# Routed experts: the turned one-hot tile from TensorE transposes, or from queue places spread over slots by DMA

## The chip, the cores and the metric

The kernel runs on one core of one Trainium2 chip. The metric is the device time of one execution in microseconds (us). The kernel before takes 484.24 us (median of 3 runs, 482.52 to 484.94).

## What is computed

A decoder of two layers over 2 x 256 tokens of width 128. Each layer has self-attention, cross-attention and a mixture of experts, each followed by a layer norm. The change touches only the last part, the second mixture of experts (64 experts, 6 of them for each of the 512 tokens, at most 64 places per expert). Cut to that part, with x as 512 rows of 128:

```python
scores = softmax(xf @ gate_w.T)                       # 512 x 64
_, idx = top_k(scores + gate_b, 6)
weights = take_along_axis(scores, idx, axis=1)
# sorted by expert: se = expert, pos = place in the expert's queue, tok = token
xb = zeros((64, 64, 128)).at[se, pos].set(xf[tok], mode='drop')
h = silu(einsum('ecd,eid->eci', xb, w1)) * einsum('ecd,eid->eci', xb, w3)   # i = 88
yb = einsum('eci,edi->ecd', h, w2)
contrib = yb[se, minimum(pos, 63)]
wf = weights.reshape(-1)[order] * (pos < 64)
y = zeros_like(xf).at[tok].add(contrib * wf[:, None])
z = silu(xf @ ws1.T) * (xf @ ws3.T) @ ws2.T           # shared expert
x = layernorm(x + y + z)
```

## The kernel before, in words

Every engine has a program of its own, and semaphores order them. Up to the last mixture of experts nothing changes. That mixture runs so:

- Routing. VectorE (DVE) forms the choice `SEL` (token on the partition, expert in the row), the weights `WT` (the score where chosen, else 0) and, from a count on TensorE, `QS`, the place of the token in the expert's queue (1, 2, ...; 0 where not chosen). L1788 to L1815.
- One-hot. DVE compares `QS` with the 64 slot numbers and writes `PH` in half precision: 8 instructions, each 8 slots wide (L1823). TensorE (PE) gathers the tokens with it (L1101, 64 matmuls of 512 columns in 8 groups), and ScalarE (ACT) copies each group from PSUM to `XBT` (L1387).
- Pair loop. The 64 experts are taken as `PAIRS` = 32 pairs by `run_pairs`: the first four and the last few pairs are written out, the others are a hardware loop of four pairs a turn. `t` is the pair, `r` = t modulo 4 its slot of the weight ring (`RING` = 4), `p` = r modulo 2 its half of double buffers.
- In step t, PE does in this order: (a) L1116, four transposes of `PW`, the weighted one-hot of pair t, into PSUM; (b) L1122, the hidden products of pair t, from `w13r` and `XBT`, after a wait for the pair's weights (`ring_full[r]`); (c) L1132, the output product of pair t-1 from `HG` and `w2r`; (d) L1138, the sum of pair t-2: four matmuls with `PM` (the turned weighted one-hot) and `YS`, adding into one PSUM bank. Each float32 matmul or weight load appears twice in the trace, each transpose once.
- In step t, ACT copies the transposes to `PM` (L1396), does silu to `GG` (L1400) and copies the output of pair t-1 to `YS` (L1406). DVE first makes `PW` for pair t+1 (`weights`, L1830, a product of `PH` and `WT`) and then `HG` (L1844).
- Weights of a pair come by two transfers of SyncE's queue (SP): `w13r` (176 KB, L461) and `w2r` (88 KB, L463, on 88 partitions). Those of the first four pairs are loaded long before; those of pair t are issued when the output product of pair t-4 is done (`e1.y`), since they take its slot.
- After pair 31, DVE adds the residual (L1850) and does the last norm, and SP stores the result.

Of the kernel before, what the change touches and what calls it, by code (L numbers as in the profile page):

```python
# [14 lines left out]
P = 128  # L15
# [30 lines left out]
C_ALL = C_LT + E0 * E0  # L46
# [5 lines left out]
def shape_constants():  # L52
    p = np.arange(P)
    c = np.zeros((P, C_ALL), np.float32)
    c[:, C_ID:C_ID + P] = np.eye(P)
    c[:, C_KM:C_KM + 4] = p[:, None] % 32 // DH == np.arange(4)
    slope = np.float32(2.0 ** -0.5 * (2.0 ** -0.5) ** np.arange(H))
    heads = [8 * (i // 4) + i % 4 + 4 * k for i in range(PAIRS_A) for k in range(2)]
    c[:, C_SL:C_SL + 2 * H] = np.repeat(slope[heads], 2)
    c[:, C_QS] = -np.float32(DH ** -0.5) / slope[p // DH]  # L60
    j = np.arange(P)
    near = np.where(j[None] <= p[:, None], j[None] - p[:, None], 1e34)
    c[:, C_REL:C_REL + BLK] = np.concatenate([near, j[None] - p[:, None] - P, near], 1)
# [4 lines left out]
    c[:, C_LT:C_ALL] = (np.arange(E0)[None] < np.arange(E0)[:, None]).reshape(1, E0 * E0)  # L68
    g = np.zeros((P, G_ALL), np.float16)
    g[:, G_CUM:G_CUM + P] = p[:, None] <= j[None]  # L70
    g[:, G_ONE:G_ONE + 512] = 1
    g[:, G_ID:G_ID + P] = np.eye(P)
    g[:, G_SLOT:G_SLOT + E1 * CAP] = np.arange(E1 * CAP)[None] // E1 + 1
    return c, g


def decoder(nc, x, ctx, mask_x0, mask_x1, consts, halfs, cols, rows, gate_rows, lora, w_a0, w_x0, wq_t_x0, wo_x0, null_kv,
            gate0, w_e0, w_a1, w_x1, w_out, gate1, w13_e1, w2_e1, ws13, ws2, out):
    with ExitStack() as stack:
# [45 lines left out]
        C = sb("C", [P, 8, P])  # L125
# [108 lines left out]
        PW = sb("PW", [P, 2, NT, 2 * CAP])  # L234
# [142 lines left out]
        def known(t):  # L377
            return isinstance(t, int)
# [13 lines left out]
        class e1:  # L392
# [14 lines left out]
            pw = sem("e1_pw")  # L407
            pw_t = sem("e1_pw_t")
# [13 lines left out]
        def _(sp):  # L422
# [30 lines left out]

            for r in range(RING):
                sp.wait_ge(ring_full[r], X0_FULL)
                sp.dma_start(w13r[:, r], w13_e1[r]).then_inc(ring_full[r], 16)
                sp.dma_start(w2r[:, r], w2_e1[r]).then_inc(ring_full[r], 16)
            with sp.Fori(1, PAIRS // RING) as i:
                for r in range(RING):
                    sp.wait_ge(e1.y, RING * i + r - RING + 1)  # L460
                    sp.dma_start(w13r[:, r], w13_e1[ds(RING * i + r, 1)].rearrange("a p k d -> (a p) k d")  # L461
                                 ).then_inc(ring_full[r], 16)
                    sp.dma_start(w2r[:, r], w2_e1[ds(RING * i + r, 1)].rearrange("a p k d -> (a p) k d")  # L463
                                 ).then_inc(ring_full[r], 16)
# [102 lines left out]
        def _(pe):  # L567
# [525 lines left out]
            pe.wait_ge(e1.parts, 2)  # L1093
            for g in range(8):
# [12 lines left out]
            def pair(t, r):  # L1107
# [38 lines left out]
        def _(act):  # L1146
            act.dma_start(C[:], ctx.rearrange("(t p) d -> p t d", p=P)).then_inc(ld.ctx, 16)
# [236 lines left out]
            nc.scalar.activation(ZG[:], ps[0:F1, 0:2, :], ACT.Silu).then_inc(e1.z_silu, 1)  # L1384
            for g in range(8):
# [26 lines left out]
        def _(dve):  # L1412
# [239 lines left out]
            def route(b):  # L1652
# [8 lines left out]
                                             cs[:, C_LT:C_ALL].unsqueeze(1).broadcast_to([P, 2, E0 * E0]), ALU.mult))  # L1661
# [164 lines left out]
            def weights(t, p):  # L1826

                if not known(t) or t >= 2:
                    dve.wait_ge(e1.pw_t, t - 1)
                nc.vector.tensor_tensor(PW[:, p].rearrange("p t (e s) -> p t e s", e=2),  # L1830
                                        PH[:, :, :, ds(2 * t, 2)].rearrange("p t s e -> p t e s"),
                                        WT[:, :, ds(2 * t, 2)].unsqueeze(3).broadcast_to([P, NT, 2, CAP]),
                                        ALU.mult).then_inc(e1.pw, 1)
# [12 lines left out]
            dve.wait_ge(e1.onehot, 8)  # L1846
            weights(0, 0)
            run_pairs(dve, pair, ahead=1)
# [68 lines left out]
```

## Time and profile before

| | |
|---|---|
| median of 3 runs | 484.24 us (482.52 to 484.94) |
| the profiled execution | 478.7 us, of which the span of instructions is 476.9 us |
| PE busy | 437.4 us, 92% of the span |
| DVE, ACT, GpSimd busy | 265.0, 264.1 and 129.1 us |
| routing of the last experts | about 362 to 372.5 us of the span |
| gather | 374.5 to 389.6 us |
| pair loop | 389.6 to 470.1 us |
| last norm and store | 470.1 to 476.9 us |

The profiled execution is 5.5 us (1.1%) under the median of the runs. All times of steps below are counted in the profiled execution, and a difference found there is put onto the median. PE, the matmuls, and PEld, the weight loads, are one engine seen twice; a matmul's duration in the timeline overlaps the next one's, so the pace of PE is read from the distance between starts.

### The profile page before, as it was taken

How to read it: one execution, taken by the hardware profiler on the slowest of the kernel's cores; microseconds unless marked ns; L12 is line 12 of the kernel's file. 1: busy time of each engine (PE TensorE's matmuls, PEld its weight loads, DVE VectorE, ACT ScalarE, POOL GpSimd, SP SyncE). 2: the span in 40 equal slices, each digit the busy share in tenths (PEclk: the TensorE clock that was granted, in tenths of full speed). 3: DMA queues.
4: the chain of work that ended last, by engine and by line, in shares of the span. 5: the costliest groups of instructions: out<-in, count | busy, mean ns of one | idle time of the engine just before them, and what ended most of it. 6: DMA issues, size and time to landing. Idle time of an engine off the chain costs nothing.

```text
span 476.9 us, 10149 instructions
## 1 busy us (share of the span) xinstructions
PE 437.4 (92%) x3526; PEld 313.5 (66%) x3526; DVE 265.0 (56%) x885; ACT 264.1 (55%) x673; POOL 129.1 (27%) x170
## 2 busy tenths in 40 slices
PE   5999998799999999999989799999977889999994
PEld 3766665556656665566979576766643458889983
DVE  1357645665555628575475547475635935455542
ACT  2268875466575737464253677688752364444441
POOL 4000012887878757970130100110000000000000
PEclk9999999899999999999999899999997999999999
DMA  8920000100101030000000000000000003333320
GB/s 266 357 86 2 1 1 18 33 19 19 34 18 33 18 108 2 1 0 1 2 0 1 2 3 2 2 1 2 1 3 0 1 2 116 113 113 108 101 86 22
DMA packets 15228, 20.23 MB, mean 42 GB/s; under 512 B 2163, under 2 KB 14027, under 8 KB 14931
## 3 DMA queue, kind: packets, MB, share of 16 engines
q1 hardware_dynamic: 14147, 19.18, 12.9%
q10 hardware_dynamic: 1040, 0.52, 0.4%
q8 instruction: 24, 0.39, 0.3%
q14 instruction: 17, 0.14, 0.1%
HBM read 19.43 MB, written 0.26 MB: 41 GB/s over the span
## 4 chain that ended last, share of the span: by engine, by line
PE 77%; DVE 8%; ACT 6%; POOL 4%; issue 3%; DMA 1%; POOLq 0%; SPq 0%; DVEq 0%; ACTq 0%
PE ps L1138 7%; PE ps L615 6%; PE ps L603 6%; PE ps L752 5%; PE ps L638 5%; PE ps L778 5%; PE ps L766 5%; PE ps L1122 4%; POOL region L527 3%; PE ps L740 3%; PE ps L1116 3%; PE ps L1101 3%; PE ps L917 3%; PE ps L1132 2%; PE ps L906 2%
## 5 line engine op out<-in xcount | busy, mean ns | idle before, releaser
L527 POOL TENSOR_SCALAR region<-region,XI 128x512 f32<-128x512 f32 x60 | 93.4, 1568 | 20.7 <-DVE XI L1572 20.7
L493 POOL TENSOR_TENSOR rstd<-ve,mhalf 128x2 f32<-128x2 f32 (+1 forms) x17 | 13.0, 765 | 306.6 <-DVE ve L1426 306.6
L1562 DVE CUSTOM_DVE_ANT_0 region<-ps,negpad,SN 128x512 f32<-128x512 f32 x64 | 46.4, 748 | 27.4 <-PE ps L752 27.4
L1162 ACT ACTIVATE region<-region,NM 128x128 f32<-128x128 f32 (+1 forms) x128 | 47.7, 449 | 7.1 <-DVE NM L1461 4.1
L1172 ACT COPY region<-ps 128x384 f32<-128x384 f32 (+1 forms) x96 | 38.2, 450 | 19.8 <-PE ps L615 19.6
L1237 ACT ACTIVATE region<-region,XM 128x513 f32<-128x513 f32 x64 | 45.7, 719 | 2.4 <-DVE XM L1562 2.4
L766 PEld LDWEIGHTS ps<-cs,region 128*128 128x128 f32 x256 | 29.3, 144 | 20.2 <-POOL region L527 11.6
L766 PE MATMUL ps<-cs,region 128*128 128x128 f32 x256 | 34.8, 280 | 6.9 <-POOL region L527 3.0
L615 PE MATMUL ps<-cs,region 128*128 128x128 f32 x256 | 40.2, 292 | 0.3 <-ACT region L1172 0.2
L1396 ACT COPY e0w<-ps 128x512 f32<-128x512 f32 x32 | 18.8, 586 | 37.8 <-PE ps L1116 37.8
L615 PEld LDWEIGHTS ps<-cs,region 128*128 128x128 f32 x256 | 28.5, 146 | 14.0 <-issue 8.8
L1138 PE MATMUL ps<-YS,e0w 128*128 128x128 f32 x256 | 36.8, 287 | 0.0
L1830 DVE TENSOR_TENSOR PW<-region,negpad 128x512 f32 (+1 forms) x32 | 33.5, 1051 | 1.8 <-issue 1.8
L1138 PEld LDWEIGHTS ps<-YS,e0w 128*128 128x128 f32 x256 | 30.9, 191 | 5.3 <-issue 5.3
L603 PE MATMUL ps<-region,QT 32*128 32x128 f32 (+1 forms) x256 | 32.1, 374 | 0.6 <-ACT QT L1208 0.6
L1844 DVE TENSOR_TENSOR HG<-GG,ps 88x128 f32<-88x128 f32 x32 | 9.1, 283 | 42.0 <-PE ps L1132 22.6
L752 PE MATMUL ps<-region 64*128 64x512 f32 x128 | 31.8, 615 | 0.0
L778 PE MATMUL ps<-region 128*64 128x256 f32 x256 | 31.2, 385 | 0.0
L1453 DVE CUSTOM_DVE_ANT_0 region<-ps,cs 128x128 f32<-128x128 f32 x64 | 19.1, 354 | 18.0 <-PE ps L603 17.8
L1453 DVE CUSTOM_DVE_ANT_0 region<-ps,negrel 128x128 f32<-128x128 f32 x64 | 19.1, 354 | 12.7 <-PE ps L603 12.5
L1584 DVE COPY region<-ps 128x512 f32<-128x512 f32 x32 | 22.0, 688 | 7.1 <-PE ps L766 6.9
L638 PE MATMUL ps<-region,VM 128*36 128x64 f32 (+2 forms) x384 | 25.0, 267 | 0.0
(231 smaller groups left out, 799.0 us busy)
## 6 DMA issues: line engine op xcount, KB each, us to landing
w13r<-in_w_e SPq DMA_DIRECT2D x32, 176.0 KB
x0ring<-in_w_x SPq DMA_DIRECT2D x16, 192.0 KB
w2r<-in_w_e SPq DMA_DIRECT2D x32, 88.0 KB
e0w<-in_w_e SPq DMA_DIRECT2D x1, 2048.0 KB
hs<-in_halfs SPq DMA_DIRECT2D x1, 1024.0 KB
C<-in_ctx ACTq DMA_DIRECT2D x1, 512.0 KB, 4.2
region<-in_wq_t_x SPq DMA_DIRECT2D x1, 512.0 KB, 5.3
wo_all<-in_wo_x SPq DMA_DIRECT2D x1, 512.0 KB, 6.1
```

Source lines behind the costliest of these rows:

```text
L527: last = nc.gpsimd.tensor_scalar(SR[:, v % HR, q, 0:S2], SR[:, v % HR, q, 0:S2], XI[:, v % HR, q:q + 1], None, ALU.mult)
L603: last = nc.tensor.matmul(ps[:, bank + k, q * P:q * P + (q + 1) * P], QT[rows, b * T + q * P:b * T + (q + 1) * P], keys[rows, r, b * T:b * ...
L615: last = nc.tensor.transpose(ps[:, PT_BANK + k, j * P:(j + 1) * P], SRA[:, g % RING_A, k, j * P:(j + 1) * P], ident)
L638: last = nc.tensor.matmul(ps[64 * k:64 * k + VW, O_BANK, pair * T + span.start:pair * T + span.stop], v[:, 2 * pair + k, :], PTA[:, g % RI ...
L752: nc.tensor.matmul(ps[:, S_BANK + 2 * k + q, :], QC[rows, u % 2, q * P:(q + 1) * P], KC[rows, u % 2, :], start=True, stop=True).then_inc(x ...
L766: last = nc.tensor.transpose(ps[:, T_BANK + half, (kt % 2) * T + q * P:(kt % 2) * T + (q + 1) * P], SR[:, v % HR, q, kt * P:(kt + 1) * P], ...
L778: last = nc.tensor.matmul(ps[XD * k:XD * k + XD, XO_BANK, (u % 2) * T:(u % 2 + 1) * T], VC[:, u % 3, kt, k * XD:(k + 1) * XD], TR[(2 * u + ...
L1138: last = nc.tensor.matmul(ps[:, O_BANK, k * P:(k + 1) * P], PM[:, (r - 2) % RING, k * P:(k + 1) * P], YS[:, p, :], start=False, stop=False ...
L1162: last = nc.scalar.activation(probs, ps[:, 2 * (g % 2) + k, cols] if stage == A1 else probs, ACT.Exp, bias=NM[:, g % RING_A, 2 * k + q:2 * ...
L1172: nc.scalar.copy(PTA[:, g % RING_A, k, 0:w], ps[:, PT_BANK + k, 0:w]).then_inc(att.flip_act, 1)
L1237: last = nc.scalar.activation(SR[:, v % HR, q, :], SR[:, v % HR, q, :], ACT.Exp, bias=XM[:, v % HR, q:q + 1], scale=-1.0, accum_out=XS[:, ...
L1562: last = nc.vector.tensor_tensor_reduce(out=SR[:, v % HR, q, 0:S2], in0=ps[:, 2 * k + q, :], in1=negpad[:, b, :], scale=1.0, scalar=SN[:, ...
```

## The change

PE no longer turns a `PW` per pair. After the routing PE turns the weights `WT` (four float32 transposes) and the places `QS` (four half-precision matmuls with the identity) once; ACT copies both into one tile `QWT`, one row of 3,072 bytes per expert: 512 places in half precision, then 512 weights in float32. SP stores it to DRAM (`queue_weight_rows`) and waits for that. For each pair SP then issues two more transfers: each reads one expert's row and writes it to all 64 partitions of that expert (0 to 63, or 64 to 127) of the ring tile `QW[r]`. DVE makes `PM` from it in one instruction: where the place equals the partition's slot number (a new constant column `C_PLACE`), the weight, else 0. `ring_full[r]` now counts all four transfers of a pair, and PE waits for all four before the hidden product of the pair. `PW` and ACT's copy L1396 are gone. Buffers of earlier stages serve as `QW`.

```diff
+            def load_rows(t, r):
+                for k in range(2):
+                    sp.dma_start(QW[r][k * CAP:(k + 1) * CAP, :],
+                                 queue_weight_rows[ds(2 * t + k, 1), :].broadcast_to([CAP, ROW])).then_inc(ring_full[r], 16)
+
             for r in range(RING):
                 sp.wait_ge(ring_full[r], X0_FULL)
-                sp.dma_start(w13r[:, r], w13_e1[r]).then_inc(ring_full[r], 16)
-                sp.dma_start(w2r[:, r], w2_e1[r]).then_inc(ring_full[r], 16)
+                load_weights(r, r)
+            sp.wait_ge(e1.rows, 2)
+            sp.dma_start(queue_weight_rows[:, :], QWT[:]).then_inc(e1.rows_stored, 16)
+            sp.wait_ge(e1.rows_stored, 16)
+            for r in range(RING):
+                load_rows(r, r)
             with sp.Fori(1, PAIRS // RING) as i:
                 for r in range(RING):
                     sp.wait_ge(e1.y, RING * i + r - RING + 1)
...
+                    load_weights(RING * i + r, r)
+                    sp.wait_ge(e1.pm, RING * i + r - RING + 1)
+                    load_rows(RING * i + r, r)
...
             pe.wait_ge(e1.parts, 2)
+            pe.wait_ge(e1.queue, 1)
+            for t in range(NT):
+                nc.tensor.transpose(ps[0:E1, Y_BANK, t * P:(t + 1) * P], WT[:, t, :], ident)
+                last = nc.tensor.matmul(ps[0:E1, PT_BANK, t * P:(t + 1) * P], QS[:, t, :], ident16, start=True, stop=True)
+            last.then_inc(e1.rows_ps, 1)
...
                 if not known(t) or t < PAIRS:
-                    pe.wait_ge(e1.pw, t + 1)
-                    if not known(t) or t >= 2:
-                        pe.wait_ge(e1.pm, t - 1)
-                    for k in range(NT):
-                        last = nc.tensor.transpose(ps[:, p, k * P:(k + 1) * P], PW[:, p, k, :], ident)
-                    last.then_inc(e1.pw_t, 1)
                     if not known(t) or t >= 2:
                         pe.wait_ge(e1.hg, t - 1)
-                    pe.wait_ge(ring_full[r], X0_FULL + (((t - r) * (32 // RING) + 32) if not known(t) else 32 * (t // RING + 1)))
+                    pe.wait_ge(ring_full[r], X0_FULL + (((t - r) * (64 // RING) + 64) if not known(t) else 64 * (t // RING + 1)))
...
                     pe.wait_ge(e1.ys, t - 1)
+                    pe.wait_ge(e1.pm, t - 1)
...
+            act.wait_ge(e1.rows_ps, 1)
+            nc.scalar.copy(QWT[:, 0:HALF].bitcast(F16), ps[0:E1, PT_BANK, :]).then_inc(e1.rows, 1)
+            nc.scalar.copy(QWT[:, HALF:ROW], ps[0:E1, Y_BANK, :]).then_inc(e1.rows, 1)
...
-                    act.wait_ge(e1.pw_t, t + 1)
-                    if not known(t) or t >= 4:
-                        act.wait_ge(e1.added, t - 3)
-                    nc.scalar.copy(PM[:, r, :], ps[:, p, :]).then_inc(e1.pm, 1)
...
-                if not known(t) or t < PAIRS - 1:
-                    weights(t + 1, 1 - p)
...
+                    if not known(t) or t >= 4:
+                        dve.wait_ge(e1.added, t - 3)
+                    dve.wait_ge(ring_full[r], X0_FULL + (((t - r) * (64 // RING) + 64) if not known(t) else 64 * (t // RING + 1)))
+                    nc.vector.scalar_tensor_tensor(PM[:, r, :], QW[r][:, 0:HALF].bitcast(F16), cs[:, C_PLACE:C_PLACE + 1],
+                                                   QW[r][:, HALF:ROW], ALU.is_equal, ALU.mult).then_inc(e1.pm, 1)
```

## Rows read from the trace of the kernel before

**Rows 1.** The page: busy time, then the granted clock in 40 slices of 11.9 us.

```profile
PE 437.4 (92%) x3526; PEld 313.5 (66%) x3526; DVE 265.0 (56%) x885; ACT 264.1 (55%) x673; POOL 129.1 (27%) x170
...
PEclk9999999899999999999999899999997999999999
```

**Rows 2.** The chain that ended last, in the loop: start, duration (us), what.

```profile
412.77 0.44 PE ps L1116 x4
413.20 0.60 PE ps L1122 x8
413.81 0.37 PE ps L1132 x4
414.18 1.09 PE ps L1138 x8
```

**Rows 3.** Stretches, columns: us, busy (count) of PE, PEld, DVE, ACT, POOL, clock, DMA share, GB/s.

```profile
440.00:450.00 10.00, 10.00 (x99) 9.04 (x98) 5.26 (x9) 4.50 (x12) 0.00 (x0) 1.00 0.38 108
```

**Rows 4.** Groups by line in the loop: busy us, mean ns, idle before and its releaser.

```profile
L1830 DVE TENSOR_TENSOR PW<-region,negpad 128x512 f32 (+1 forms) x30 | 31.6, 1052 | 1.8 <-issue 1.8
L1396 ACT COPY e0w<-ps 128x512 f32<-128x512 f32 x32 | 18.8, 586 | 37.8 <-PE ps L1116 37.8
L1844 DVE TENSOR_TENSOR HG<-GG,ps 88x128 f32<-88x128 f32 x32 | 9.1, 283 | 42.0 <-PE ps L1132 22.6 <-ACT GG L1400 15.2 <-PE ps L1122 4.2
```

**Rows 5.** Line 1733, a product of the kind that DVE will do per pair, 512 elements.

```profile
L1733 DVE SCALAR_TENSOR_TENSOR negrel<-mask_words,negrel x1: 683/683/683, 255.5 to 255.5; 128x512 f32<-128x512 uint8 x1
```

**Rows 6.** Timeline of the loop: SP's two issues of a pair.

```profile
411.87 0.33 SPq L461 DMA_DIRECT2D w13r<-in_w_e  x1
...
412.38 0.32 SPq L463 DMA_DIRECT2D w2r<-in_w_e  x1
```

**Rows 7.** Stretches (as Rows 3) after the issue at 411.87: the first bytes and the last.

```profile
412.50:412.75 0.25, 0.25 (x5) 0.25 (x4) 0.25 (x1) 0.00 (x0) 0.00 (x0) 1.00 0.00 0
412.75:413.00 0.25, 0.25 (x5) 0.25 (x3) 0.25 (x1) 0.00 (x0) 0.00 (x0) 1.00 0.54 96
...
414.00:414.25 0.25, 0.25 (x5) 0.15 (x2) 0.04 (x1) 0.14 (x2) 0.00 (x0) 1.00 0.06 16
```

**Rows 8.** Stretches while the first four pairs' weights queue up behind one another.

```profile
172.50:173.00 0.50, 0.50 (x7) 0.50 (x6) 0.00 (x0) 0.00 (x0) 0.50 (x1) 1.00 0.97 300
173.00:173.50 0.50, 0.50 (x7) 0.50 (x6) 0.00 (x0) 0.00 (x0) 0.41 (x3) 1.00 1.01 349
173.50:174.00 0.50, 0.50 (x7) 0.38 (x5) 0.00 (x0) 0.00 (x0) 0.00 (x0) 1.00 0.96 305
```

**Rows 9.** Stretches of the opening loads, the broadcast ones from 10 us on.

```profile
8.00:9.00 1.00, 0.33 (x1) 0.36 (x2) 0.00 (x0) 0.53 (x1) 0.00 (x0) 1.00 1.06 422
...
10.00:11.00 1.00, 1.00 (x5) 0.82 (x4) 1.00 (x3) 0.24 (x1) 0.00 (x0) 1.00 1.04 334
11.00:12.00 1.00, 1.00 (x7) 0.78 (x8) 0.63 (x2) 0.60 (x2) 0.00 (x0) 1.00 1.12 159
12.00:13.00 1.00, 1.00 (x10) 0.82 (x9) 0.00 (x0) 0.00 (x0) 0.00 (x0) 1.00 1.08 74
```

**Rows 10.** The page's DMA issues: size, and us from issue to landing.

```profile
out<-X SPq DMA_DIRECT2D x2, 128.0 KB, 1.9
```

**Rows 11.** Timeline from the gather's last copy to the first output product.

```profile
388.54 1.01 ACT L1387 COPY region<-ps 128x512 f32<-128x512 f32 x1 [0.69 <-PE ps L1101]
...
390.10 0.77 PE L1122 MATMUL ps<-region,w13r 128*88 128x64 f32 x8
...
391.84 0.44 PE L1132 MATMUL ps<-w2r,HG 88*64 88x128 f32 x4
```

**Rows 12.** Timeline: the first weight load issued in the loop, and the last pair's hidden product.

```profile
392.46 0.35 SPq L461 DMA_DIRECT2D w13r<-in_w_e  x1
...
465.50 0.77 PE L1122 MATMUL ps<-region,w13r 128*88 x8
```

More of the change, by code:

```diff
@@ L45 @@
 C_ID, C_KM, C_SL, C_QS, C_REL, C_SUM, C_NH, C_HALF, C_LT = 0, 128, 132, 164, 165, 549, 677, 805, 807
-C_ALL = C_LT + E0 * E0
+C_PLACE = C_LT + E0 * E0
+C_ALL = C_PLACE + 1
 G_CUM, G_ONE, G_ID, G_SLOT = 0, 128, 640, 768
@@ L67, in shape_constants @@
     c[:, C_HALF:C_HALF + 2] = p[:, None] // XD == np.arange(2)
-    c[:, C_LT:C_ALL] = (np.arange(E0)[None] < np.arange(E0)[:, None]).reshape(1, E0 * E0)
+    c[:, C_PLACE] = p % CAP + 1
+    c[:, C_LT:C_PLACE] = (np.arange(E0)[None] < np.arange(E0)[:, None]).reshape(1, E0 * E0)
     g = np.zeros((P, G_ALL), np.float16)
@@ L124, in decoder @@
         XTP = sb("XTP", [P, B, PAD])
-        C = sb("C", [P, 8, P])
+        C_flat = sb("C", [P, 8 * P])
+        C = C_flat[:].rearrange("p (t d) -> p t d", t=8)
         CN = sb("CN", [P, 8, P])
@@ L233, in decoder @@
         HG = sb("HG", [F1, 2, 2 * CAP])
-        PW = sb("PW", [P, 2, NT, 2 * CAP])
+        HALF, ROW = N // 2, N // 2 + N
+        QWT = sb("QWT", [E1, ROW])
+        queue_weight_rows = nc.dram_tensor("queue_weight_rows", (E1, ROW), F32)
+        rows_in = sb("rows_in", [P, ROW])
+        QW = tuple(a[:, first:first + ROW]
+                   for a, first in ((C_flat, 0), (CNT, 0), (region2, 4096), (rows_in, 0)))
         YS = sb("YS", [P, 2, P])
@@ L406, in decoder @@
             z_mult = sem("e1_z_mult")
-            pw = sem("e1_pw")
-            pw_t = sem("e1_pw_t")
+            rows_ps = sem("e1_rows_ps")
+            rows = sem("e1_rows")
+            rows_stored = sem("e1_rows_stored")
             pm = sem("e1_pm")
@@ L452, in _, with load_weights @@
                 sp.dma_start(x0ring[:, u % WRING], w_x0[u % XC]).then_inc(ring_full[u % WRING], 16)
+            def load_weights(t, r):
+                if known(t):
+                    pair_13, pair_2 = w13_e1[t], w2_e1[t]
+                else:
+                    pair_13 = w13_e1[ds(t, 1)].rearrange("a p k d -> (a p) k d")
+                    pair_2 = w2_e1[ds(t, 1)].rearrange("a p k d -> (a p) k d")
+                sp.dma_start(w13r[:, r], pair_13).then_inc(ring_full[r], 16)
+                sp.dma_start(w2r[:, r], pair_2).then_inc(ring_full[r], 16)
+            def load_rows(t, r):
+                for k in range(2):
+                    sp.dma_start(QW[r][k * CAP:(k + 1) * CAP, :],
+                                 queue_weight_rows[ds(2 * t + k, 1), :].broadcast_to([CAP, ROW])).then_inc(ring_full[r], 16)
             for r in range(RING):
                 sp.wait_ge(ring_full[r], X0_FULL)
-                sp.dma_start(w13r[:, r], w13_e1[r]).then_inc(ring_full[r], 16)
-                sp.dma_start(w2r[:, r], w2_e1[r]).then_inc(ring_full[r], 16)
+                load_weights(r, r)
[4 more added lines that the diff above has]
+                load_rows(r, r)
             with sp.Fori(1, PAIRS // RING) as i:
@@ L460, in _ @@
                     sp.wait_ge(e1.y, RING * i + r - RING + 1)
[L461 to L464, printed above, removed]
+                    load_weights(RING * i + r, r)
+                    sp.wait_ge(e1.pm, RING * i + r - RING + 1)
+                    load_rows(RING * i + r, r)
             tiles_out = out.rearrange("(t p) d -> p t d", p=P)
@@ L1146, in _ @@
         def _(act):
-            act.dma_start(C[:], ctx.rearrange("(t p) d -> p t d", p=P)).then_inc(ld.ctx, 16)
+            act.dma_start(C, ctx.rearrange("(t p) d -> p t d", p=P)).then_inc(ld.ctx, 16)
             nc.scalar.preload_act_table(ACT.Exp)
@@ L1660, in route @@
                 then(nc.vector.tensor_tensor(eq.rearrange("p t a b -> p t (a b)"), eq.rearrange("p t a b -> p t (a b)"),
-                                             cs[:, C_LT:C_ALL].unsqueeze(1).broadcast_to([P, 2, E0 * E0]), ALU.mult))
+                                             cs[:, C_LT:C_PLACE].unsqueeze(1).broadcast_to([P, 2, E0 * E0]), ALU.mult))
                 then(nc.vector.tensor_tensor(gt, gt, eq, ALU.add))
@@ L1825, in _ @@
                                         ALU.is_equal).then_inc(e1.onehot, 1)
[L1826 to L1833, printed above, removed]
             def pair(t, r):
                 p = r % 2
-                if not known(t) or t < PAIRS - 1:
-                    weights(t + 1, 1 - p)
                 if not known(t) or t < PAIRS:
@@ L1845, in pair @@
                                             ALU.mult).then_inc(e1.hg, 1)
-            dve.wait_ge(e1.onehot, 8)
-            weights(0, 0)
-            run_pairs(dve, pair, ahead=1)
+                    if not known(t) or t >= 4:
[3 more added lines that the diff above has]
+                                                   QW[r][:, HALF:ROW], ALU.is_equal, ALU.mult).then_inc(e1.pm, 1)
+            run_pairs(dve, pair)
             dve.wait_ge(e1.added, PAIRS)
```

## Prediction, made before the changed kernel was built or run

> **What bounds the kernel now.** I read the page first: PE is busy 92% of the span, at the full granted clock in all but a few slices [rows 1]. The chain of waits says the same of the pair loop: it is PE from end to end, four pieces a pair, 0.44 us for the transposes, 0.60 for the hidden products, 0.37 for the output product, 1.09 for the sum, together 2.50 us [rows 2]. In the stretches of the loop PE has no idle time, the clock is 1.00, and the DMA engines are busy 0.38 of the time with 108 GB/s [rows 3]. So what each pair costs is PE's work, and ACT, DVE and DMA have room. The question is what is the bound when 0.44 us of PE work go and 384 KB of DMA work come.
>
> **What leaves the loop.** Of PE, the transposes: 2.50 - 0.44 = 2.06 us a pair, the least that the loop can take. Of ACT, the copy of 586 ns; of DVE, the product of 1052 ns [rows 4]. DVE gets one scalar_tensor_tensor over 512 elements; the nearest row is one of 683 ns [rows 5]. DVE then does 0.68 + 0.28 [rows 4] = 0.97 us a pair, under half of 2.06, so it costs nothing; without that cover (a pair in which the rows come late) it would add its 0.7 us once. The new waits of DVE (on the sum of pair t-4, and on `ring_full`, for which PE has waited already) hold up only the next pair's `HG`, which PE needs a whole step later. PE's wait for `pm` stands before the sum of pair t-2, two steps after that tile can be made. No cost.
>
> **Ahead of the loop.** PE gets eight small instructions, which lie on the path, since the gather behind them is PE's. Priced at the transposes' 0.44 us per four [rows 2] they take 0.9 us at most, nothing at least if they ran in the wait for the first one-hot; I take 0.8. ACT's two copies (586 ns each for 512 elements, [rows 4]) end before its first gather copy. The store of 192 KB takes about as long as the output store of 128 KB, 1.9 us [rows 10], and with eight row transfers behind it at the rate found below (0.5 MB/us at best, 0.2 at worst, so 3 to 8 us) the first four pairs' rows are there at 387 us or so, before the loop asks at 390.4: hidden, with 3 us to spare. The loop's head gains: the first hidden product waited from 389.55 (end of the last copy) to 390.10 for transposes, and then silu stood behind ACT's copy; the output product of pair 0 came at 391.84 [rows 11]. Without both it follows 0.8 us sooner. Head and gather cancel, and pair 0's output is at 391.84 as before.
>
> **The DMA of a pair.** Before: 176 + 88 = 264 KB (270 kB, decimal). After: two times 64 copies of 3,072 bytes more, 393 kB, together 663 kB. The price has two parts.
> The weights' part from the stretch where four pairs' loads stand in a queue, the engines busy 0.96 to 1.01: 300, 349 and 305 GB/s, mean 318 [rows 8]. 270 / 318 = 0.85 us a pair.
> The rows' part has no row of its own: no transfer before writes one half of the partitions with a row repeated. Lower bound: loads of whole tensors, 422 GB/s [rows 9], 0.93 us. The nearest rows are the loads that also repeat one DRAM row over partitions (`row`, `grow`, two masks, 561 kB by their sizes); by the order of the queue and the sizes ahead of them they fill the stretch 10 to 13 us, where the engines are fully busy (1.04 to 1.12) and move 334, 159 and 74 GB/s [rows 9]: 567 kB in 3 us, 189 GB/s, so 2.08 us a pair. Upper bound: the two worse slices alone, (159 + 74) / 2 = 117 GB/s, 3.4 us. I take 2.0, beside the mean of those loads, since one of them is made of 288-byte pieces. D = 0.85 + 2.0 = 2.85 us of DMA a pair, between 1.8 and 4.2.
>
> What the trace doesn't show is why copies of one row should be slower. Here the Trainium skill has a mechanism. SBUF — State Buffer, "Door 1: The DMA port swizzle", says that partitions 0 to 63 lie on only eight of the sixteen ports, and gives 196 GB/s for such a transfer of 1 MiB against 328 for all partitions. Each row transfer here is of that kind. By that rule the rows take 393 / 196 = 2.0 us, an estimate, and the sum would be the one above; by the whole-tensor rate of the trace it would be the first rival's. The nearest thing here, the 88-partition `w2r`, doesn't decide it.
>
> **SP's queue.** Two issues stand 0.51 us apart [rows 6]. Four a pair, with two waits at some 0.05 us, an estimate, take 4 x 0.51 + 0.1 = 2.15 us, just over PE's 2.06 and under D.
>
> **Latency of the ring.** The first bytes come 0.9 us after the issue, and the weights are in 2.2 us after it [rows 6, 7]. The two row transfers follow the weights' by 1.0 and 1.5 us at issue. From the output product of pair t-4 to the hidden product of pair t there are, at 2.06 a step, 3 x 2.06 - 1.1 (hidden and output product of step t-3) - 0.2 = 4.9 us; 0.9 + D + 0.3 = 4.05 fits. So what matters is not the latency but D against 2.06 (PE), 2.15 (SP) and 2.50 (now).
>
> **The sum.** With D the largest, the DMA engines never rest from the first load of the loop on. It is issued at 392.46 [rows 12]; first bytes 0.9 later, 393.4; 28 pairs x 2.85 = 79.8, so 473.2; 0.3 us to the semaphore: 473.5. Pair 31's hidden product, now at 465.50 [rows 12], can start then, 8.0 us later than before, and what follows it is unchanged. The profiled execution (478.7, 5.5 under the median) would go to 486.7, the median from 484.24 to **492 us**. The break-even is D = (465.5 - 0.3 - 393.4) / 28 = 2.56 us: below it the kernel gains.
> PE then waits 0.8 us in each pair. In the opening, where PE is idle for whole microseconds, the granted clock stays 1.00 [rows 9], so I add nothing for it.
>
> **Rivals.**
> (1) Rows at the full rate, faster. D = 1.8, and SP's 2.15 is the bound, or PE's 2.06. From pair 2 to pair 31 are 29 steps: 29 x (2.50 - 2.15) = 10.2 less, with 2.06 12.8 less. Some loss from two limits so near each other: 2.2, 8.7 less. 471.5 to 476, say 475 us. For it: the first of the broadcast slices moved 334 GB/s, so repeating a row is not slow in itself [rows 9]; 2,048 bytes to all 128 partitions. Against: the two slices after it, and that each of the new transfers reaches half the partitions. It decides from rows above 393 / (2.2 - 0.85) = 291 GB/s. Chance 0.29.
> (2) D at the break-even. The two halves go to different partitions, and if some DMA engines run ahead by one transfer they overlap: rows at 1.6 to 1.75 us, D 2.45 to 2.6. 481 to 486, near no change. Chance 0.15.
> (3) The repeated read is itself slow, as in the slices of 159 and 74 GB/s: D = 0.85 + 3.4 = 4.25, 28 x 1.4 = 39 more than forecast, up to 531 us. Against: the first slice, and the slices last only 2 us. Its milder form, rows at 2.6 us, gives 509. Chance 0.08.
> That the change doesn't do what it says (the load of rows not ready for the first pairs, since the store takes far longer than 1.9 us) would cost a stall of some us once; that lies within the range.
>
> **How the numbers follow.** Forecast, DMA-bound at D 2.65 to 3.1, 486.5 to 499 us: 0.48. The rivals: 0.29, 0.15, 0.08. The range must take in rival 1, which holds 0.29, and the forecast's own: 472 to 502 leaves out most of rival 3 and the edges of the others. The measurement can tell about 0.5%, 2.4 us. Faster by more: rival 1 and a quarter of rival 2, 0.33. Same (481.8 to 486.7): 0.12. Slower: 0.55.
>
> **What the profile after would show.** In the loop the DMA share near 1.0 and some 230 GB/s; the hidden products waiting for DMA, PE's idle time 0.5 to 1.0 us a pair, and the distance between hidden products 2.6 to 3.1 us after the first few pairs, which run at 2.06 from the filled ring. SP's issues would come far apart, each after its wait. If rival 1 holds, SP's issues follow each other at 0.5 us without a break, the DMA share is 0.8, and over 290 GB/s move. DVE's new instruction should be 0.6 to 0.75 us; over 1.5 it would matter. The first pair's hidden product at 390.4; later than 391, and the store or the first rows were not hidden. I would be wrong if the two halves of a pair ran beside each other in the DMA engines, since I add them.

## The result and the profile after

The changed kernel takes **498.88 us** (median of 4 runs, 497.78 to 499.56) against 483.38 us for the kernel before in the same comparison; the ratio is 1.040, 95% interval 1.028 to 1.052. It is slower, on the side that was forecast and within the range of 472 to 502, but by 15.5 us where the forecast had 8. The profiled execution took 498.4 us, its span is 496.6 us.

The page of the changed kernel, busy time, the granted clock, and then what the DMA engines moved in the 40 slices:

```profile
PE 433.7 (87%) x3406; PEld 304.0 (61%) x3406; DVE 253.9 (51%) x885; ACT 246.5 (50%) x643; POOL 129.1 (26%) x170
...
PEclk9999999899999999999999999999979989999998
DMA  8910001001010210000000000000002499899980
```

PE has barely less work than in [rows 1] and 19.7 us more span. Seven of the last eight slices, which are the pair loop, now show the DMA engines busy for 0.8 of the time or more. Stretches of the loop, columns as in [rows 3]:

```profile
398.00:400.00 2.00, 0.26 (x3) 0.06 (x1) 0.15 (x1) 0.00 (x0) 0.00 (x0) 1.00 0.80 248
400.00:402.00 2.00, 1.80 (x13) 1.36 (x13) 0.00 (x0) 0.27 (x1) 0.00 (x0) 0.61 0.97 231
402.00:404.00 2.00, 2.00 (x12) 2.00 (x11) 0.96 (x2) 0.27 (x1) 0.00 (x0) 0.53 1.04 222
...
422.00:424.00 2.00, 2.00 (x11) 1.67 (x12) 0.94 (x2) 0.54 (x2) 0.00 (x0) 0.50 0.47 116
...
440.00:450.00 10.00, 7.22 (x66) 5.95 (x65) 3.38 (x8) 1.75 (x7) 0.00 (x0) 1.00 0.96 213
```

In 440 to 450 PE is busy 7.2 of 10 us, the DMA engines 0.96 of the time, and they move 213 GB/s; where [rows 3] had 0.38 and 108. A pair's 663 kB at 211 to 213 GB/s are 3.1 us, and that is the pace. The other four rows hold something that I had not expected and come back to below: twice in the loop the granted clock falls to about half.

The chain of waits around one pair (start, duration, what):

```profile
436.12 0.39 PE ps L1157 x4
...
436.68 0.34 SPq L469
...
437.21 0.32 SPq L470
...
437.72 0.48 SPq L474
...
438.20 0.05 issue
438.25 0.05 SPq L474
438.30 0.04 issue
438.33 0.03 SPq L474
438.36 0.03 issue
438.39 6.54 DMA region<-queue_weight_rows
444.94 0.26 issue
445.19 0.83 PE ps L1147 x8
```

The output product of one pair (L1157) frees the slot, SP starts the fourth of its transfers 1.9 us later, and that one takes 6.5 us to land, more than two pairs' time, while the loads of the pairs ahead are still on their way. Then PE's hidden product (L1147) can start. The issue rows are worth a look for later: each of SP's issues is led by 0.2 us of short pieces, and the row transfers hold SP for 0.48 us where the weights hold it for 0.34 and 0.32.

The timeline of the head and of the last pair, for [rows 11, 12]:

```profile
375.15 0.11 PEld L1122 LDWEIGHTS ps<-cs,negpad 128*64 128x64 f32 x1
...
376.68 0.24 PE L1123 MATMUL ps<-hs,QS 128*64 128x128 f16 x1
...
376.85 0.39 PE L1132 MATMUL ps<-region,XH 128*128 128x512 f16 x1
...
390.88 1.01 ACT L1416 COPY region<-ps 128x512 f32<-128x512 f32 x1 [0.69 <-PE ps L1132]
...
391.94 1.47 PE L1147 MATMUL ps<-region,w13r 128*88 128x64 f32 x16 [1.10 <-ACT region L1416]
...
393.53 0.44 PE L1157 MATMUL ps<-w2r,HG 88*64 88x128 f32 x4
...
394.17 0.36 SPq L469 DMA_DIRECT2D w13r<-in_w_e  x1
...
400.20 1.23 PE L1147 MATMUL ps<-region,w13r 128*88 x8 [1.94 <-DMA C<-queue_weight_rows]
...
485.06 0.85 PE L1147 MATMUL ps<-region,w13r 128*88 x8 [0.15 <-issue]
```

The last pair's hidden product starts at 485.06 instead of 465.50, 19.6 us later, and what follows it is as before. Of these, 1.7 us are there at the first output product (393.53 against 391.84) and 17.9 us come in the loop.

**How runs are compared below.** The loop starts at very different times in different profiles, from 387 to 398 us, because the granted clock sits at half for some microseconds in the stage ahead of it, in some executions longer than in others. So beside the times I give the loop's length in each profile, from the first hidden product to the last group of it (first and last start of one line): 75.9 us before, 93.8 us after.

```profile
L1147 PE MATMUL ps<-region,w13r x256: 219/242/355, 391.9 to 485.7; 128*88 x112, 128*88 128x64 f32 x16
```

| kernel | us, median | ratio to before (95%) | loop, us | GB/s in a 10 us stretch of the loop |
|---|---|---|---|---|
| changed | 498.9 | 1.040 (1.028 to 1.052) | 93.8 | 211 |
| full_repeat | 485.3 | 1.007 (1.001 to 1.012) | 76.3 | 270 |
| half_distinct | 493.5 | 1.026 (1.018 to 1.034) | 99.8 | 200 |
| full_distinct | 479.8 | 0.996 (0.990 to 1.001) | 72.9 | 281 to 295 |
| act_queue | 498.8 | 1.038 (1.029 to 1.046) | 93.5 | 217 |
| split_wait | 495.7 | none given | 88.4 | 225 |
| thin_rows | 487.4 | 1.017 (1.013 to 1.020) | 78.1 | 110 |
| thin_act | 470.2 | 0.986 (0.977 to 0.995) | 62.9 | 137 |
| half_weights | 486.2 | 1.016 (1.002 to 1.029) | 79.0 | 206 |
| interleaved | 482.8 | 0.996 (0.990 to 1.002) | 75.9 | 267 |
| interleaved_half | 479.4 | 0.987 (0.982 to 0.993) | 70.2 | 225 |
| interleaved_half_split | 471.4 | 0.989 (0.982 to 0.996) | 64.4 | 255 |
| interleaved_split | 472.8 | 0.979 (0.973 to 0.986) | 68.9 | 295 |

The ratios come from undisturbed runs alone, so they need not equal the quotient of the medians; the profiles of half_distinct, interleaved_half and interleaved_split fell in a run of the disturbed kind, and their loop lengths are upper ends.

### The profile page after: what moved, and what is told of

Read it like the earlier page. It is cut to its first block, busy times and chain, and to the rows that moved or that the text cites. A ratio compares the mean times of both kernels' runs of the same rounds, so it can differ in the third digit from the quotient of the medians.

```text
span 496.6 us, 10028 instructions
## 1 busy us (share of the span) xinstructions
PE 433.7 (87%) x3406; PEld 304.0 (61%) x3406; DVE 253.9 (51%) x885; ACT 246.5 (50%) x643; POOL 129.1 (26%) x170
## 4 chain that ended last, share of the span: by engine, by line
PE 63%; DMA 12%; DVE 8%; ACT 6%; issue 4%; POOL 4%; SPq 3%; POOLq 0%; DVEq 0%; ACTq 0%
PE ps L641 6%; PE ps L629 5%; PE ps L778 5%; PE ps L664 5%; PE ps L804 5%; PE ps L792 5%; DMA region<-queue_weight_rows 4%; DMA rows_in<-queue_weight_rows 3%; POOL region L553 3%; PE ps L766 3%; PE ps L1132 3%; PE ps L943 3%; PE ps L1147 2%; PE ps L932 2%; DMA C<-queue_weight_rows 2%
## 5 line engine op out<-in xcount | busy, mean ns | idle before, releaser
L1198 ACT COPY region<-ps 128x384 f32<-128x384 f32 (+1 forms) x96 | 38.2, 450 | 19.7 <-PE ps L641 19.6
L1147 PE MATMUL ps<-region,w13r 128*88 (+1 forms) x256 | 27.1, 251 | 23.8 <-DMA region<-queue_weight_rows 7.4
L1425 ACT ACTIVATE GG<-ps 88x128 f32<-88x128 f32 x32 | 8.7, 273 | 73.8 <-PE ps L1147 73.8
L792 PEld LDWEIGHTS ps<-cs,region 128*128 128x128 f32 x256 | 29.3, 144 | 20.2 <-POOL region L553 11.6
L1147 PEld LDWEIGHTS ps<-region,w13r 128*88 128x88 f32 x256 | 23.4, 162 | 29.0 <-issue 27.3
L1164 PE MATMUL ps<-YS,e0w 128*128 128x128 f32 x256 | 38.6, 297 | 0.0
L1164 PEld LDWEIGHTS ps<-YS,e0w 128*128 128x128 f32 x256 | 32.5, 199 | 5.6 <-issue 5.6
L1478 DVE CUSTOM_DVE_ANT_0 region<-ps,cs 128x128 f32<-128x128 f32 x64 | 19.1, 354 | 17.9 <-PE ps L629 17.7
```

The costliest lines, as they stand in the source:

```text
L792: last = nc.tensor.transpose(ps[:, T_BANK + half, (kt % 2) * T + q * P:(kt % 2) * T + (q + 1) * P], SR[:, v % HR, q, kt * P:(kt + 1) * P], ...
L1147: last = nc.tensor.matmul(ps[0:F1, 2 + p, k * CAP:(k + 1) * CAP], w13r[:, r, 2 * (k % 2) + k // 2, :], XBT[:, ds(2 * t + k % 2, 1), :].rea ...
L1164: last = nc.tensor.matmul(ps[:, O_BANK, k * P:(k + 1) * P], PM[:, (r - 2) % RING, k * P:(k + 1) * P], YS[:, p, :], start=False, stop=False ...
L1198: nc.scalar.copy(PTA[:, g % RING_A, k, 0:w], ps[:, PT_BANK + k, 0:w]).then_inc(att.flip_act, 1)
```

## The experiments

**Theory P** (from the prediction): the DMA engines are the bound, and the row transfers are slow because each reaches only 64 partitions. **Rival R**: they are slow because one DRAM row is read 64 times over. **Rival B**: neither, only bytes and the number of transfers count. The first three runs are the other cells of that square.

**full_repeat**: the same bytes and the same repeated source, but all partitions.

```diff
                 for k in range(2):
-                    sp.dma_start(QW[r][k * CAP:(k + 1) * CAP, :],
-                                 queue_weight_rows[ds(2 * t + k, 1), :].broadcast_to([CAP, ROW])).then_inc(ring_full[r], 16)
+                    sp.dma_start(QW[r][:, k * (ROW // 2):(k + 1) * (ROW // 2)],
+                                 queue_weight_rows[ds(2 * t + k, 1), 0:ROW // 2].broadcast_to([P, ROW // 2])
+                                 ).then_inc(ring_full[r], 16)
```

> The two row transfers of a pair keep their bytes (192 KB each) and their repeated source row, but each writes half a row (1,536 bytes) to all 128 partitions instead of a row to 64; the one-hot tile then has wrong contents. Theory P (a transfer that reaches 64 partitions runs at about half rate): DMA time per pair falls from 3.1 to 1.9 us, PE or SP is the bound at 2.1 to 2.25 us a pair, 470 to 478 us. Rival R (reading one DRAM row 64 times over is slow): DMA share stays near 1.0 and GB/s near 211, 495 to 505 us. Rival B (only the bytes and the number of transfers count): the same as R.

Measured 485.3 us, 13.5 less than the changed kernel, and a loop of 76.3 us, 17.5 less. The stretch, and then the durations of SP's issues of the rows for one of the four slots (min/median/max ns):

```profile
440.00:450.00 10.00, 9.25 (x83) 7.72 (x84) 3.79 (x8) 2.15 (x8) 0.00 (x0) 1.00 0.91 270
```

```profile
L474 SPq DMA_DIRECT2D CNT<-queue_weight_rows x16: 332/333/432, 385.9 to 465.1; - x16
```

With the same bytes, source rows and number of transfers, the engines move 270 instead of 213 GB/s once each transfer reaches all partitions. R and B are out as the main cause. The edit changes two more things: the pieces are half as long, and SP's issue of a row falls from 480 to 333 ns, which I had not foreseen. Neither is the cause of the gain, as interleaved (long pieces, 267 GB/s) and act_queue (an issue taken off SP, no gain) show below. P's number was missed, though: not 2.1 to 2.25 us a pair but some 2.45 (663 / 270), at a DMA share of 0.91. SP is already close behind the DMA engines here: from 395 to 465 us it waits for a free slot only nine times, and its steps without a wait take 2.15 to 2.3 us. So 270 GB/s need not be the most that such transfers can reach.

**half_distinct**: 64 partitions, but a different row for each.

```diff
-                                 queue_weight_rows[ds(2 * t + k, 1), :].broadcast_to([CAP, ROW])).then_inc(ring_full[r], 16)
+                                 queue_weight_rows[:, :]).then_inc(ring_full[r], 16)
```

> The row transfers write 64 partitions as in the changed kernel, but read the whole table, a different DRAM row for each partition; the contents are wrong, the bytes the same. SP's issue of them has a fixed address, so it may be 0.1 us shorter. Theory P: nothing changes, 211 GB/s in the loop, 495 to 502 us. Rival R: rows at the full rate, 400 GB/s, 470 to 478 us.

```profile
440.00:450.00 10.00, 6.76 (x62) 5.54 (x60) 2.84 (x6) 1.47 (x6) 0.00 (x0) 1.00 0.95 200
```

493.5 us, nowhere near R's 470 to 478, and in its profile the engines are as full and no faster than in the changed kernel. P holds. The interval of its ratio overlaps the changed kernel's, so the 5 us between the medians are not shown to be a gain. SP's issue was not shorter, as I had expected of a fixed address, but longer: 526 to 597 ns by the medians of the four slots. It was not the bound, since SP waited for a free slot 19 times between 400 and 465 us.

**full_distinct**: both edits, and the table is stored from a tile of zeros.

```diff
+                    sp.dma_start(QW[r][:, k * (ROW // 2):(k + 1) * (ROW // 2)],
+                                 queue_weight_rows[:, :].rearrange("e (h c) -> (e h) c", h=2)).then_inc(ring_full[r], 16)
```

> Both at once: 128 partitions, a different piece of 1,536 bytes for each, from a table of zeros; same bytes, so the sums of the experts are zero. Theories P and R both expect the full rate, 470 to 478 us; if it is at 495 or more, neither holds and the bytes as such are the price (B). If this one is fast and both single edits are slow, the two causes add.

```profile
430.00:440.00 10.00, 9.48 (x89) 7.91 (x88) 3.79 (x8) 2.44 (x10) 0.00 (x0) 1.00 0.92 294
```

479.8 us, 2 above what was expected, 5.5 under full_repeat; the loop is 3.4 us shorter. The repeated read may cost that much, not more. But SP's two row issues also have fixed addresses here, 0.81 us together against 0.86, so this is not settled.

**act_queue**: the whole result, with the second row of a pair issued by ACT.

```diff
-                    load_rows(RING * i + r, r)
+                    load_rows(RING * i + r, r, (0,))
...
+                if not known(t) or 1 <= t <= PAIRS - 4:
+                    slot = (r + 3) % RING
+                    act.wait_ge(e1.pm, t)
+                    act.dma_start(QW[slot][CAP:2 * CAP, :],
+                                  queue_weight_rows[ds(2 * t + 7, 1), :].broadcast_to([CAP, ROW])
+                                  ).then_inc(ring_full[slot], 16)
```

> The changed kernel whole, but the second row transfer of a pair is issued by ACT on its own queue in the loop. Theory P: the two halves can now run beside each other and reach all partitions at once, so DMA time per pair falls towards 1.9 to 2.4 us and the kernel to 472 to 485 us; if the DMA engines take the two queues in turn but in step, it stays at 499. Rival R: no change of DMA time, 495 to 502 us. If SP's issue were the limit, ACT's queue would also help, but then SP's issues would have followed one another without a break, which they do not.

```profile
450.00:460.00 10.00, 7.22 (x64) 5.96 (x65) 2.85 (x6) 1.61 (x6) 0.00 (x0) 1.00 1.02 216
```

498.8 us, no gain. Two queues to the two halves don't run beside each other any better than one, and SP's issue time was not what held the changed kernel. P's weaker clause came true, its hope did not. (In this profile the granted clock also fell, to 0.57 from 430 to 440 us; the stretch shown is one at 1.00, and there the DMA share is 1.02.)

**split_wait**: PE waits for the weights alone, DVE for the rows.

```diff
-                                 queue_weight_rows[ds(2 * t + k, 1), :].broadcast_to([CAP, ROW])).then_inc(ring_full[r], 16)
+                                 queue_weight_rows[ds(2 * t + k, 1), :].broadcast_to([CAP, ROW])).then_inc(rows_full[r], 16)
...
-                    pe.wait_ge(ring_full[r], X0_FULL + (((t - r) * (64 // RING) + 64) if not known(t) else 64 * (t // RING + 1)))
+                    pe.wait_ge(ring_full[r], X0_FULL + (((t - r) * (32 // RING) + 32) if not known(t) else 32 * (t // RING + 1)))
```

> The changed kernel whole, with the rows on semaphores of their own: PE waits ahead of the hidden product for the weights alone, DVE for the rows. Theory T (the throughput of the DMA engines, 3.1 us a pair, is the bound): the wait only moves, from PE's hidden product to DVE's one-hot product and PE's sum; 494 to 500 us. Rival L (the latency of a pair's four transfers against the ring's slack is the bound): the rows get over one step more of time, the DMA share falls, and the kernel gains 5 to 15 us, 484 to 494.

The stretch, and then the largest wait of PE in the loop (us in total, times, longest):

```profile
440.00:450.00 10.00, 7.40 (x66) 5.94 (x64) 3.28 (x7) 1.62 (x6) 0.00 (x0) 1.00 0.94 226
```

```profile
PE ps L1148 <- DMA w2r<-in_w_e: 17.6, 23, 1.2
```

The median is 495.7 us, but the four runs spread from 490 to 501 and no ratio came of them, so the time does not decide between T and L. The profiled execution took 492.3 us, within L's range, and its loop is 5.4 us shorter. But the DMA share did not fall, as L asked: it is 0.94, at 226 GB/s, and PE still waits, now for `w2r`, which is issued behind the rows of the pair before. So the throughput is the main term, and the wait's place a smaller one, of some 5 us of the loop in this one profile.

**thin_rows** takes the bytes away and keeps everything else.

```diff
-                    load_rows(RING * i + r, r)
+                    load_rows(RING * i + r, r, 32)
...
+                    sp.dma_start(QW[r][k * CAP:(k + 1) * CAP, 0:size],
+                                 queue_weight_rows[ds(2 * t + k, 1), 0:size].broadcast_to([CAP, size])
+                                 ).then_inc(ring_full[r], 16)
```

> The number of transfers and all waits stay, but in the loop the row transfers move 128 bytes to each partition in place of 3,072, so the tiles keep the contents of the first four pairs (wrong sums). Theory T: all of the loss is bytes; the bound is PE at 2.06 or SP's four issues at 2.2 to 2.3 us a pair, from 499 to 473 to 479 us. If SP's issues or the waits were the price, it would stay above 485.

SP's issues in the timeline, and then SP's waits from 385 to 470 us:

```profile
430.85 0.38 SPq L469 DMA_DIRECT2D w13r<-in_w_e  x1
...
431.42 0.32 SPq L470 DMA_DIRECT2D w2r<-in_w_e  x1
...
431.93 1.14 SPq L474 DMA_DIRECT2D CNT<-queue_weight_rows  x2
...
433.33 0.38 SPq L469 DMA_DIRECT2D w13r<-in_w_e  x1
...
435.74 0.43 SPq L469 DMA_DIRECT2D w13r<-in_w_e  x1
...
438.66 0.34 SPq L469 DMA_DIRECT2D w13r<-in_w_e  x1
...
441.25 0.38 SPq L469 DMA_DIRECT2D w13r<-in_w_e  x1
```

```profile
SPq L469 <- PE ps L1158: 10.2, 1, 10.2
```

487.4 us: the expectation of theory T, 473 to 479, was wrong. With almost no row bytes the kernel is still 1.7% slower than before. The DMA engines are at 0.40, and SP never waits after its first wait: it issues without a break. The four pairs of one turn of its loop take 441.25 - 430.85 = 10.4 us, 2.60 a pair (2.48, 2.41, 2.92 and 2.59; the next expectation takes 2.45, which holds for the first two alone). A second bound stood behind the first. **Theory S**: SP's queue takes that time for its four issues of a pair, more than the 2.50 that the whole pair took before.

**thin_act** tests it: the edits of thin_rows and act_queue together.

```diff
+                    act.dma_start(QW[slot][CAP:2 * CAP, 0:32],
+                                  queue_weight_rows[ds(2 * t + 7, 1), 0:32].broadcast_to([CAP, 32])
```

> As thin_rows (128 bytes per partition in the loop, stale tiles), and the second row transfer of a pair is issued by ACT. In thin_rows SP issued without a break, 2.45 us a pair. Theory S (SP's issue time is the bound once the bytes are gone): SP now has three issues, about 1.8 us a pair, so PE is the bound at 2.06 and the kernel falls by 28 x 0.4 = 11 us, 487 to 476 (473 to 479). If something else held thin_rows up (the wait for a row's landing), it stays at 484 to 488.

```profile
430.00:440.00 10.00, 10.00 (x100) 8.91 (x96) 4.75 (x10) 2.54 (x10) 0.00 (x0) 1.00 0.52 135
```

470.2 us, 17 less than thin_rows, more than the 11 expected; the loop falls from 78.1 to 62.9 us, and in the stretch shown PE is never idle. The 11 had been worked out from 2.45 us a pair for SP. With 2.60, and with the 62.9 / 31 = 2.03 that PE has now, they become 28 x 0.57 = 16. S is shown. And 62.9 is 13.0 us under the loop before: this is what the removed transposes are worth when nothing is in their way, 29 x 0.44 = 12.8 in the prediction's rival 1.

**half_weights**: the weights of the rows in half precision, so 2,048 bytes.

```diff
-        HALF, ROW = N // 2, N // 2 + N
+        HALF, ROW = N // 2, N
...
-                                                   QW[r][:, HALF:ROW], ALU.is_equal, ALU.mult).then_inc(e1.pm, 1)
+                                                   QW[r][:, HALF:ROW].bitcast(F16), ALU.is_equal, ALU.mult).then_inc(e1.pm, 1)
```

> The changed kernel with the rows' weights in half precision: still two transfers to 64 partitions each, 2,048 bytes in place of 3,072. By bytes, D = 0.85 + 262 kB / 172 GB/s = 2.37 us; by SP's issues 2.45. Both say 483 to 488 us. If the DMA time of a row transfer did not go with its bytes, 495 or more.

```profile
440.00:450.00 10.00, 8.48 (x76) 6.89 (x76) 3.14 (x8) 2.15 (x8) 0.00 (x0) 1.00 0.71 199
```

486.2 us, as expected, and level with thin_rows: the DMA share is down to 0.71, and SP's issues take the same 10.4 us for four pairs (429.97 to 440.36) as in thin_rows, so of its two bounds it is SP's that is left. Bytes alone could not make the change pay.

**interleaved** attacks both: one transfer a pair, to all partitions. The slots of the two experts alternate over the partitions, and `HG` gets zeros in the columns of the other expert, written once.

```diff
-                for k in range(2):
-                    sp.dma_start(QW[r][k * CAP:(k + 1) * CAP, :],
-                                 queue_weight_rows[ds(2 * t + k, 1), :].broadcast_to([CAP, ROW])).then_inc(ring_full[r], 16)
+                sp.dma_start(QW[r],
+                             queue_weight_rows[ds(2 * t, 2), :].unsqueeze(0).broadcast_to([CAP, 2, ROW])
+                             ).then_inc(ring_full[r], 16)
...
+    c[:, C_PLACE] = p // 2 + 1
...
+                        last = nc.tensor.matmul(ps[:, 4 + q, 0:P], HG[:, q, k, :, :].rearrange("f s e -> f (s e)"),
+                                                w2r[:, rr, k, :], start=(k == 0), stop=(k == 1))
...
+                        last = nc.vector.tensor_tensor(HG[:, p, k, :, k], GG[:, p, k * CAP:(k + 1) * CAP],
+                                                       ps[0:F1, 2 + p, (2 + k) * CAP:(3 + k) * CAP], ALU.mult)
```

> Result whole. The slots of the two experts of a pair alternate over the partitions, so one transfer of 384 KB with 128 pieces of 3,072 bytes writes all partitions; the output product takes zero-filled HG tiles of 128 columns in two accumulating products, and DVE writes HG in two instructions. Theory P and its measured size (1,536-byte pieces to all partitions gave 485): rows at 270 GB/s or better and one issue less, D near 2.3 us, 476 to 486 us. If the number of ports were not the cause, 495 or more.

**interleaved_half** is the same with the half-precision weights of half_weights.

> As the run before, and the weights of the rows are kept in half precision, so a piece is 2,048 bytes and a pair's rows 262 kB. If DMA bytes are the bound: D = 0.85 + 262 / 270 = 1.8 us, under PE's 2.06 to 2.15; 470 to 477 us, the first version under the kernel before. If something else (the waits, the clock) sets the pace it stays where the run before is.

**interleaved_half_split** adds the separate semaphores of split_wait, and **interleaved_split** is that with the weights back in float32.

> interleaved_half (slots alternate over all partitions, one transfer a pair, half-precision weights) with the rows on semaphores of their own, so PE waits for the weights alone before the hidden product. In interleaved_half PE still waited 0.2 to 0.5 us in most pairs for the rows. If that wait was the only one left: PE's pace 2.1 to 2.2 us in place of 2.3, 473 to 478 us, 1 to 2% under the kernel before. If the weights land as late as the rows: no gain, 479 us.

> interleaved_half_split with the weights back in float32: one transfer of 128 pieces of 3,072 bytes a pair, rows on semaphores of their own. If bytes set the pace again (663 kB at the 270 GB/s of the interleaved run, 2.45 us a pair), it stays at 478 to 484 us, level with the kernel before, and the half-precision weights were needed for the gain. If the separate semaphores were what gave it, 470 to 475.

One stretch of each, in this order:

```profile
440.00:450.00 10.00, 8.17 (x78) 7.75 (x77) 4.04 (x12) 2.16 (x8) 0.00 (x0) 1.00 0.90 267
```

```profile
440.00:450.00 10.00, 9.79 (x95) 9.42 (x94) 4.54 (x15) 2.69 (x10) 0.00 (x0) 1.00 0.80 244
```

```profile
430.00:440.00 10.00, 9.91 (x100) 9.72 (x99) 5.06 (x15) 2.54 (x10) 0.00 (x0) 1.00 0.84 255
```

```profile
430.00:440.00 10.00, 9.81 (x94) 9.44 (x94) 4.82 (x15) 2.70 (x10) 0.00 (x0) 1.00 0.95 311
```

interleaved came out at 482.8, within its expectation and level with the kernel before: 267 GB/s where the changed kernel had 213, with pieces as long as there. SP is not its bound, with three issues a pair and 19 waits for a free slot between 400 and 465 us; PE waits for rows. interleaved_half at 479.4 fell short of its 470 to 477; PE still waited for rows.

With semaphores of their own for the rows the two versions are at 471.4 and 472.8 us, PE busy over 9.8 of 10 us in the stretches shown. For float32 the separate semaphores are shown to be what gave it: the ratio goes from 0.996 (0.990 to 1.002) to 0.979 (0.973 to 0.986), the loop from 75.9 to 68.9 us. For half precision they are not: the ratios, 0.987 before and 0.989 after, are the same within their intervals, and only the loop of one profile each (70.2 and 64.4 us) speaks for a gain. For the float32 version I had expected 478 to 484, by the 270 GB/s of full_repeat; it moved 311 in the stretch shown, 285 to 299 in the two after it. The transfers of interleaved are the same and moved 267, so that rate was held down by the waits, and the engines could do more. With the DMA time near PE's, the place of the wait matters. The half-precision weights are not needed: the intervals of the two last versions overlap. Both are faster than the kernel before, by 1 to 2%; interleaved_split computes everything in the types of the changed kernel.

## Why the prediction was right in direction and wrong in size

**What bounds the kernel: right.** PE before, the DMA engines after, share near 1.0, hidden products waiting for rows. I named 230 GB/s, the profile has 211 to 213. PE waits for rows ahead of 23 of the 28 hidden products whose rows are loaded in the loop, 22.5 us in all.

**PE 2.06 us a pair, ACT and DVE free: right.** thin_act's loop runs at 62.9 / 31 = 2.03. DVE's new instruction takes 742 ns where I took 683. Nobody waits for it.

**The DMA of a pair, D: the step that failed, by its size.** "I take 2.0" for the rows, 2.85 for D. From the first load at 394.17 + 0.9 + 0.3 to the last pair's hidden product at 485.06 there are 89.7 us for 28 pairs, 3.20 a pair. 28 x 0.35 = 9.9 us of the 11.6 that the forecast is short of in the profile (19.6 against 8.0). By 211 GB/s D is 3.14, which is 8 of the 9.9 us. If the weights still cost 0.85, the rows take 3.14 - 0.85 = 2.29 us, 172 GB/s; this is an estimate, as no run measures the rows alone. The opening's broadcast loads had 189 [rows 9], and I had rounded on the fast side of it.

The remaining 0.06 a pair, 1.7 us, has no experiment. "The DMA engines never rest from the first load of the loop on" was wrong: their share is 0.68 from 395 to 400 us, while the loop's first loads arrive, 0.76 from 420 to 430, after the low clock, and 0.74 from 480 to 484.

The reason for which I took 189 GB/s was not the right one, however, and that it came near is luck: those opening loads reach all partitions and repeat a row. Repeating a row costs at most some 5 us of the whole (full_distinct against full_repeat), and the number of partitions that a transfer reaches is what counts (full_repeat, interleaved). The Trainium skill (SBUF — State Buffer, "Door 1: The DMA port swizzle") gives 196 GB/s for a transfer of 1 MiB to partitions 0 to 63 and 328 for one to all. The traces agree in direction: 213 GB/s for a pair's whole traffic in the changed kernel, 270 in full_repeat. The size of 196 is not tested here, since the 172 are an estimate and for smaller transfers among others.

**Latency of the ring: wrong for the first pair that needs it.** I had 4.05 us from a pair's first issue to its landing. Pair 4 is the first that is loaded in the loop: its first issue is at 394.17, and its hidden product waits until 400.20, 6.0 us later, 1.94 of them idle. SP's four issues alone, from the start of the first to the end of the last, take 2.7 us there, where I had some 1.8. Later in the loop the engines are full and D decides; but interleaved_split, with its rows awaited later, shows that this wait is worth some us once D comes near PE's pace.

**Ahead of the loop: mis-sized.** Priced at 0.8 us, PE's eight small instructions hold the gather up from 375.15 to 376.85, 1.7 us. They alternate between float32 and half precision and stand 0.2 us apart, where the four transposes in a row of [rows 2] stood 0.11 apart. The head's gain was 0.65 us where I had 0.8: the output product of pair 0 starts 1.64 us after the last copy's end (393.53 - 391.89), 2.29 before (391.84 - 389.55). That leaves about 1.0 us, and the routing ahead was 0.7 us later in this profile: together the 1.7 us. The store and the first rows were hidden, as forecast: PE's first wait for rows is in pair 4. My own sign for the opposite, a first hidden product later than 391, was a bad one: it came at 391.94, for the two reasons just given.

**SP's queue: wrong, and hidden by D.** I put 2.15 us on four issues; the pace is 2.60 (thin_rows). I had priced the row transfers by the issues of the weights [rows 6], but these transfers to 64 partitions hold SP for 0.48 us and not 0.33, 0.3 us a pair; the rest lies between the issues, up to 0.64 us at the turn of SP's loop. In the forecast case this cost nothing, as D was larger. In **rival 1** it is decisive: that rival said 475 us with rows at full rate, and thin_rows, with almost no row bytes, is at 487. So rival 1, to which I gave 0.29, could not have happened with these four issues, however fast the rows, and faster had too high a chance.

**PE's idle time and the clock: wrong.** I "add nothing for it" since the opening's idle microseconds left the clock at 1.00 [rows 9]. In the loop PE was busy 0.26 of the 2 us from 398 to 400, and in the 4 us after that the granted clock was 0.61 and 0.53, that is at its lower level of 1.2 GHz, and not 2.4, for most of them. While the DMA engines were behind, this cost nothing (402 to 404, share 1.04). At 422 to 424 it did, after PE had been busy 0.05 of the 2 us from 418 to 420: the clock was 0.50, PE busy throughout, and the DMA engines down to 0.47, with a pair's transfers waiting for PE. I read it as one to two microseconds, from a share of 0.47 over 2 us and 0.72 over the next 2, an estimate; it was not taken apart by a run.

**Rivals 2 and 3.** The halves gained nothing from each other, in one queue or in two (act_queue). The repeated read is not what made the rows slow: half_distinct, without it, moved 200 GB/s, and full_repeat, with it, 270.

## What to carry to other kernels

Work that goes from an engine to DMA has three prices, and each must lie under the pace that is to be reached: bytes over the rate of that very shape of transfer, the issue time of the queue (count times its own duration for that shape), and the wait's place. Take each price away by itself in an experiment: here the second bound showed only when the first was gone. Here two transfers that each reach half the partitions were worth merging into one that reaches all (498.9 against 482.8 us), and that paid in full only when PE no longer waited for it a step too early (472.8).

## What the runs showed of the hardware

- A transfer's issue on SP depends on its shape and its source (medians by slot): 479 to 494 ns for 64 partitions from one repeated row, with 3,072 bytes or 128 bytes each; 526 to 597 ns for 64 partitions from 64 different rows (half_distinct); 333 ns for 128 partitions from one repeated piece (full_repeat); 390 to 432 ns for 128 different pieces (full_distinct); 549 to 572 ns for 128 partitions from two rows in turn (interleaved). In act_queue ACT's issue of the 64-partition transfer took 482 to 485 ns.
- The same 393 kB of rows beside the same 270 kB of weights: 211 GB/s in all when each row transfer reaches 64 partitions, 270 when each reaches 128, 267 when one transfer of 128 pieces reaches them, and up to 311 with that one when PE waits for it later (interleaved_split). A second queue for one of the two halves made no difference (212 to 235 GB/s where the clock was 1.00).
- A loop in which PE waits for data can lose the clock too. In the changed kernel PE was busy 0.26 of the 2 us from 398 to 400 and 0.05 of those from 418 to 420, and after each the granted clock was at 0.50 to 0.73 for some 4 us. It does not always do so: in half_distinct PE waited for rows from 400 to 480 us, busy 5.9 to 7.6 of each 10 us, at a clock of 1.00. A drop ahead of the loop, longer in some executions than in others, moves the loop's start between profiles; compare the loops themselves.
